# Two tables of sums for a layer's routed experts, and weight loads that wait for their buffers alone

## The chip, the cores and the metric

The kernel runs as one program on one core of a Trainium2 chip. The metric is the device time of one execution in microseconds; the profile is one further execution of the same program, recorded by the hardware profiler. Engines are called TensorE (PE, with its weight loads PEld), VectorE (DVE), ScalarE (ACT), GpSimd (POOL) and SyncE (SP); 16 DMA engines serve them all. SP issues the plain transfers, GpSimd the indirect ones (gathers, scatters, adds by row index).

## The reference

Two layers on x of 4 x 512 tokens of width 512. Layer 0 is a cross attention made of one product with the context, and then a mixture of experts: 64 experts, the 6 best for each token, at most 64 tokens for an expert, plus a shared expert that sees every token. Layer 1 is a retention block and a second mixture. What matters here is the end of layer 0 and the start of layer 1:

```
x = x + cross_attention(layernorm(x), context)
g = x_normed[tokens of e] @ w_gate[e];  u = ... @ w_up[e]      # 512 -> 352, each of 64 experts
y = (silu(g) * u) @ w_down[e]                                  # 352 -> 512
routed[token] += weight * y                                    # each token up to 6 times
x = x + routed + shared(x_normed)
layer 1: layernorm(x), retention, second mixture
```

## The kernel before

**The stages.** `cross_attention` runs first. While it computes, SP also fills the table `total0` in device memory (T + 128 rows of 512 floats) with zeros: 16 transfers of 256 KB from the tile `zeros`. `route0` normalises, chooses the experts, writes the normalised rows to the table `rows` and the lists of tokens to `list0`, and preloads the weights of the first two pairs of experts. `experts_and_shared0` computes the experts. `retention` opens layer 1: its function `layernorm` adds the routed sums to x and normalises, then come the heads. A block ends with a barrier of all engines.

**The experts' stage.** 64 experts are worked off as 32 pairs j. A tile of 128 rows holds 64 tokens of the pair's even expert and 64 of its odd one (M = 64). Weights are in two buffers i = j % 2: `gate_up`, two transfers of 1,408 KB, one for each expert e, with a semaphore of its own for each buffer and expert, `gu_in[i][e]`; and `down` with `down_rest`, 1,024 and 384 KB, with the semaphore `down_in[i]`. Each engine has its own loop over the pairs:

- TensorE: `gate` (both experts' gate and up products), a piece of the shared expert (`shared.tensor`, eight pieces in a unit of 256 tokens: six gate/up pieces, then two down pieces), `turn_h`, `turn_rows` of the next pair, `go_down`.
- ScalarE: silu, the copy of the turned rows, and `store`, which scales the result into the buffer y[i] and signals `y_ready`.
- VectorE: `multiply` (L1521, once a pair), the shared expert's products, the copies of the turned h.
- GpSimd: `gather` fetches the 128 rows of a later pair by index (L1385). `add` waits for all earlier adds, copies the target indices (L1394, L1395), waits for y, and issues two indirect DMAs that add 64 rows each to `total0` (L1403), one for each expert. The queue's order is gather(j + 2), add(j), gather(j + 3), add(j + 1). Both experts of a pair can hold the same token, so both adds can hit the same row of the one table, and the second waits for the first to land (`added`).
- SP: `load_gate_up` and `load_down`, in the order gate_up(j), down(j - 1), gate_up(j + 1), down(j). `load_gate_up` waits for `gated` (the buffer's last reader), then for `gu_in[1 - i][1]`, the last gate_up transfer of the pair before; between its two transfers it waits for `down_in[i]`, the `down` transfers issued before. `load_down` waits for `downed`, its buffer's last reader, and for `gu_in[1 - i][0]`, the first gate_up transfer of the next pair.

**The layernorm of layer 1.** SP fetches `total0` in four batches of 512 rows (1 MB) into the double buffer y; a third and fourth wait until `summed` says that the buffer is free. GpSimd adds y to x tile by tile (16 adds, L389), VectorE takes statistics (L399) and works out mean and root batch by batch (L402 to L408), ScalarE normalises, TensorE turns. At its end SP preloads the retention heads' tables (`preload`). The tile `heads.o` (128 x 16 x 512) is allocated over the whole of retention and first written by the heads.

Of the kernel before, what the change touches and what calls it, by code (L numbers as in the profile page):

```python
# [5 lines left out]
F32 = mybir.dt.float32  # L6
# [8 lines left out]
P = 128  # L15
B = 4
# [91 lines left out]
def cross_attention(pg):  # L108

    nc, x, bank = pg.nc, pg.x, pg.bank  # L110
    with ExitStack() as ctx:
# [59 lines left out]
        with nc.Block() as block:  # L171
            @block.sync
            def _(sp):
                sp.dma_start(pg.const[:], pg.dram["const"]).then_inc(const_in, 16)
                for b in range(B):
                    sp.dma_start(x[:, TB * b:TB * b + TB, :],
                                 pg.dram["x"][b].rearrange("(n p) d -> p n d", p=P)).then_inc(x_in[b], 16)
                for b in range(B):
                    sp.dma_start(c[:, TB * b:TB * b + TB, :],
                                 pg.dram["context"][b].rearrange("(n p) d -> p n d", p=P)).then_inc(c_in[b], 16)  # L180
                sp.dma_start(mask[:], pg.dram["mask"].rearrange("p (b d) -> p b d", b=B)).then_inc(mask_in, 16)
                for layer in range(2):
                    sp.dma_start(pg.dram[f"list{layer}"], pg.dram[f"unused{layer}"]).then_inc(listed, 16)
                sp.wait_ge(zeroed, 1)
                for n in range(NT):
                    sp.dma_start(pg.dram["total0"][n * P:(n + 1) * P, :], zeros[:]).then_inc(listed, 16)
                sp.wait_ge(listed, 32 + 16 * NT)

            @block.gpsimd
            def _(pool):  # L190
# [166 lines left out]
                multiply(NT - 1)  # L357


def layernorm(pg, name, routed, preload):  # L360

    nc, x, bank = pg.nc, pg.x, pg.bank
    with ExitStack() as ctx:
# [7 lines left out]
        tmp = pg.sb(ctx, name + "_tmp", [P, NT])  # L371
        shift = pg.sb(ctx, name + "_shift", [P, NT])
        dve = pg.sem(name + "_dve")
        fetched = [pg.sem(f"{name}_fetched{b}") for b in range(B)]
        summed = pg.sem(name + "_summed")
        var_ready = pg.sem(name + "_var_ready")
        sd_ready = pg.sem(name + "_sd_ready")
        normed = pg.sem(name + "_normed")
# [4 lines left out]
        with nc.Block() as block:  # L383
            @block.gpsimd
            def _(pool):
                for n in range(NT):
                    b = n // TB
                    pool.wait_ge(fetched[b], 16)
                    nc.gpsimd.tensor_tensor(x[:, n, :], x[:, n, :], y[:, b % 2, n % TB, :], ALU.add  # L389
                                            ).then_inc(summed, 1)  # L390

            @block.vector
            def _(v):
                link = Chain(v, dve)
                for b in range(B):
                    four = slice(TB * b, TB * b + TB)
                    for n in range(TB):
                        v.wait_ge(summed, TB * b + n + 1)
                        last = nc.vector.bn_stats(stats[:, n, :], x[:, TB * b + n, :])  # L399
                    link(last)  # L400
                    for n in range(TB):
                        last = nc.vector.bn_aggr(mv[:, TB * b + n, :], stats[:, n, :])  # L402
                    link(last)
                    link(nc.vector.tensor_scalar(var[:, four], mv[:, four, 1], LN_EPS, None, ALU.add))
                    nc.vector.tensor_copy(tmp[:, four], var[:, four]).then_inc(var_ready, 1)
                    v.wait_ge(sd_ready, b + 1)
                    rsqrt_steps(nc, link, rs[:, four], var[:, four], sd[:, four], tmp[:, four])
                    nc.vector.scalar_tensor_tensor(out=shift[:, four], in0=mv[:, four, 0], scalar=-1.0, in1=rs[:, four],  # L408
                                                   op0=ALU.mult, op1=ALU.mult).then_inc(shift_ready, 1)

            @block.scalar
            def _(act):
                def normalise(b):
                    act.wait_ge(var_ready, b + 1)
                    nc.scalar.activation(sd[:, TB * b:TB * b + TB], var[:, TB * b:TB * b + TB],
                                         ACT.Sqrt).then_inc(sd_ready, 1)
                    act.wait_ge(shift_ready, b + 1)
                    for n in range(TB * b, TB * b + TB):
                        if n >= 4:
                            act.wait_ge(turned, n - 3)  # L420
                        nc.scalar.activation(xh[:, n % 4, :], x[:, n, :], ACT.Identity, bias=shift[:, n:n + 1],
                                             scale=rs[:, n:n + 1]).then_inc(normed, 1)

                def copies(b):
                    for n in range(TB * b, TB * b + TB):
                        act.wait_ge(turned, n + 1)
                        nc.scalar.copy(pg.xnT[:, :, n * P:(n + 1) * P],
                                       bank[n % 4][:].rearrange("p (k t) -> p k t", k=KC)).then_inc(copied, 1)

                for b in range(B):  # L430
                    normalise(b)
                    copies(b)

            @block.tensor
            def _(pe):
                for n in range(NT):
                    pe.wait_ge(normed, n + 1)
                    if n >= 4:
                        pe.wait_ge(copied, n - 3)
                    for k in range(KC):  # L440
                        last = nc.tensor.transpose(bank[n % 4][:, k * P:(k + 1) * P], xh[:, n % 4, k * P:(k + 1) * P],
                                                   pg.ident)
                    last.then_inc(turned, 1)

            @block.sync
            def _(sp):
                for b in range(B):
                    if b >= 2:
                        sp.wait_ge(summed, TB * (b - 1))
                    sp.dma_start(y[:, b % 2], routed[b * S:(b + 1) * S, :].rearrange("(n p) d -> p n d", p=P)  # L450
                                 ).then_inc(fetched[b], 16)
                preload(sp)


# [830 lines left out]
def experts_and_shared0(pg, weights, shared):  # L1285
# [9 lines left out]
    with ExitStack() as ctx:  # L1295
# [18 lines left out]
        targets_ready = pg.sem("e0_targets_ready")  # L1314
        rows_in = [pg.sem(f"e0_rows_in{i}") for i in range(2)]
        cleared = pg.sem("e0_cleared")
        added = pg.sem("e0_added")
        sums_done = pg.sem("e0_sums_done")
        row_turned = pg.sem("e0_row_turned")
        xT_ready = pg.sem("e0_xT_ready")  # L1320
# [10 lines left out]
        with nc.Block() as block:  # L1331
            @block.sync
            def _(sp):
                def load_gate_up(j, i):


                    sp.wait_ge(gated, j - 1)
                    sp.wait_ge(gu_in[1 - i][1], (j - 2 + i) * 8 + 16)
                    weights.load_gate_up(sp, j, i, 0)
                    sp.wait_ge(down_in[i], (j - 2 - i) * 16 + 32)  # L1340
                    weights.load_gate_up(sp, j, i, 1)

                def load_down(j, i):
                    sp.wait_ge(downed, j - 1)
                    if not (isinstance(j, int) and j == N - 1):
                        sp.wait_ge(gu_in[1 - i][0], (j + i) * 8 + 16)
                    weights.load_down(sp, j, i)

                lines = dram["list0"].rearrange("(p t) c -> p t c", p=P)
# [26 lines left out]
            def _(pool):  # L1376
# [12 lines left out]

                def add(j, i):  # L1390
                    if not (isinstance(j, int) and j == 0):
                        pool.wait_ge(added, 32 * j)
                    pool.sem_inc(sums_done, 1)
                    nc.gpsimd.tensor_copy(targets[i][:, 0:1], entries[0:M, j, 0:1]).then_inc(targets_ready, 1)  # L1394
                    nc.gpsimd.tensor_copy(targets[i][:, 1:2], second[:, j, 0:1]).then_inc(targets_ready, 1)  # L1395
                    pool.wait_ge(targets_ready, (j + 1) * 2)
                    pool.wait_ge(y_ready, j + 2)
                    pool.sem_inc(waited, 1)
                    for e in range(2):
                        if e:  # L1400
                            pool.wait_ge(added, 32 * j + 16)
                            pool.sem_inc(waited, 1)
                        nc.gpsimd.indirect_dma_start(  # L1403
                            out=dram["total0"],
                            out_offset=bass.IndirectOffsetOnAxis(ap=targets[i][:, e:e + 1], axis=0),
                            in_=y[i][e * M:(e + 1) * M, :], in_offset=None, bounds_check=T + P - 1,
                            compute_op=ALU.add).then_inc(added, 16)


                for i in range(2):  # L1410
# [14 lines left out]
                    add(2 * q + 1, 1)  # L1425
                add(N - 2, 0)
                add(N - 1, 1)
                pool.wait_ge(added, 32 * N)

            @block.tensor  # L1430
            def _(pe):
# [354 lines left out]
def retention(pg):  # L1786

    with ExitStack() as outer:  # L1790
        with ExitStack() as ctx:
            heads = Retention(pg, outer, ctx)
            layernorm(pg, "ln1", routed=pg.dram["total0"], preload=heads.preload)
            retention_heads(pg, ctx, heads)
        with ExitStack() as ctx:
            retention_out(pg, ctx, heads)
# [434 lines left out]
```

## Time and profile before

| | |
|---|---|
| median of 3 runs | 1769.92 us (1763.11 to 1771.04) |
| the profiled execution's own time | 1771.23 us |
| its span, first to last instruction | 1769.5 us |
| mean granted TensorE clock | 0.924 |
| TensorE / VectorE / ScalarE / GpSimd busy | 78% / 29% / 23% / 37% of the span |
| experts of layer 0, first to last product on VectorE | 334.63 to 807.07 us |
| layernorm of layer 1, from the first fetch to the first product of the heads | 835.31 to 880.74 us |

Times of rows are microseconds from the start of the span unless marked ns. In a timeline a row is: start, duration, engine, line, operation, output <- input, count, and in brackets how long the engine sat idle before it and what ended that. Consecutive instructions of one kind are merged into one row with a count. SPq and POOLq are the queues' own instructions, such as the issue of a DMA. A DMA "lands" when its semaphore is raised.

### The profile page before, as it was taken

The numbers are of one execution on the slowest core, as the hardware profiler recorded it, in microseconds if no ns is written. First come the engines' busy times: TensorE is split into PE (matmuls) and PEld (weight loads), VectorE is DVE, ScalarE is ACT, GpSimd is POOL, SyncE is SP. The second block draws the span as 40 slices with busy tenths as digits, with TensorE's granted clock in tenths as the row PEclk, the third lists the DMA queues.
The fourth block names the chain that finished last, engine by engine and source line by source line (L and its number), as shares of the span: only waits on it lengthen the run. The fifth ranks groups of instructions, "written<-read, shape, count | busy, mean of one in ns | idle before, by whom it ended". The sixth has DMA issues, their size and how long they took to land. (4 is left out here: it accounts for less than half of the span.)

```text
span 1769.5 us, 18493 instructions
## 1 busy us (share of the span) xinstructions
PE 1381.3 (78%) x5751; PEld 808.9 (46%) x5753; DVE 512.5 (29%) x1338; ACT 406.3 (23%) x691; POOL 658.5 (37%) x621
## 2 busy tenths in 40 slices
PE   0238998688888888884499899789568888988895
PEld 0016765344443443441355477566334444444442
DVE  7886672001000001000511366456301111111110
ACT  3532230011111111110433211222012222222221
POOL 0660677223222322322440244046424444444442
PEclk9968999799989999997599999889889999999998
DMA  8006310499989899992421000752465445545443
GB/s 320 0 0 251 143 49 1 149 344 324 315 303 323 320 314 331 315 308 47 176 85 49 12 1 1 286 134 63 112 123 94 79 90 92 82 86 85 86 59 42
DMA packets 86970, 265.13 MB, mean 150 GB/s; under 512 B 26700, under 2 KB 29516, under 8 KB 73312
## 3 DMA queue, kind: packets, MB, share of 16 engines
q1 hardware_dynamic: 56176, 209.50, 33.3%
q0 software_dynamic: 30720, 54.69, 17.5%
q8 instruction: 40, 0.66, 0.2%
q14 instruction: 34, 0.28, 0.1%
HBM read 219.96 MB, written 48.69 MB: 152 GB/s over the span
## 5 line engine op out<-in xcount | busy, mean ns | idle before, releaser
L1628 POOL DMA_INDIRECT out<-x_res,e_entries x80 | 125.9, 1574 | 261.5 <-DMA out<-x_res,e_entries 192.8
L1665 PE MATMUL bank<-e_gate_up,x_res 128*128 x640 | 222.0, 490 | 0.8 <-ACT x_res L1711 0.8
L1403 POOL DMA_INDIRECT total<-e_y,e_targets x64 | 91.8, 1434 | 251.4 <-DMA total<-e_y,e_targets 206.2
L1685 PE MATMUL bank<-e_down,x_res 96*128 x320 | 153.8, 603 | 15.4 <-DMA e_down<-in_down 14.8
L1447 PE MATMUL bank<-e_gate_up,e_xT 128*64 128x352 f32 x1024 | 159.9, 465 | 0.7 <-ACT e_xT L1489 0.7
L497 PE MATMUL bank<-r_xnT,s_gate_up 128*128 128x256 f32 (+2 forms) x640 | 150.8, 394 | 3.9 <-DVE x_res L529 3.9
L1665 PEld LDWEIGHTS bank<-e_gate_up,x_res 128*128 128x128 f32 x640 | 116.4, 192 | 66.0 <-issue 3.2
L497 PEld LDWEIGHTS bank<-r_xnT,s_gate_up 128*128 128x128 f32 (+2 forms) x640 | 114.3, 182 | 36.1 <-issue 8.7
L506 PE MATMUL bank<-s_down,s_hT 128*128 128x512 f32 (+2 forms) x256 | 120.4, 611 | 10.3 <-DVE s_hT L524 10.3
L622 POOL DMA_INDIRECT list<-r_entries,r_slots x96 | 94.6, 986 | 82.6 <-DVE r_entries L845 54.3
L1521 DVE TENSOR_TENSOR e_h<-e_silu,bank 128x352 f32<-128x352 f32 x32 | 16.7, 522 | 347.5 <-ACT e_silu L1493 347.5
L1447 PEld LDWEIGHTS bank<-e_gate_up,e_xT 128*64 128x64 f32 x1024 | 77.7, 139 | 86.7 <-issue 71.8
L1653 PE MATMUL bank<-const,x_res 128*128 128x128 f32 x320 | 52.9, 289 | 60.2 <-DMA x_res<-rows,e_entries 60.0
L978 POOL DMA_INDIRECT list<-r_entries,r_slots x64 | 63.9, 998 | 95.5 <-DVE r_slots L1187 76.9
L1748 DVE COPY x_res<-bank 96x256 f32<-96x256 f32 x80 | 33.6, 420 | 214.4 <-PE bank L1675 214.4
L1619 POOL DMA_INDIRECT x_res<-rows,e_entries x80 | 83.7, 1046 | 26.6 <-issue 23.9
L1742 DVE TENSOR_TENSOR x_res<-x_res,bank 128x192 f32<-128x192 f32 x80 | 28.4, 354 | 217.0 <-ACT x_res L1717 217.0
L497 PE MATMUL bank<-e_s_xT,s_gate_up 128*128 128x256 f32 (+1 forms) x384 | 88.9, 384 | 0.0
L1466 PE MATMUL bank<-e_down,e_hT 128*64 128x512 f32 x256 | 77.3, 733 | 13.6 <-DVE e_hT L1527 13.6
L1653 PEld LDWEIGHTS bank<-const,x_res 128*128 128x128 f32 x320 | 34.8, 142 | 106.7 <-DMA x_res<-rows,e_entries 104.5
L1685 PEld LDWEIGHTS bank<-e_down,x_res 96*128 96x128 f32 x320 | 55.5, 193 | 55.8 <-issue 55.5
L1723 ACT ACTIVATE x_res<-bank,e_entries 128x512 f32<-128x512 f32 x80 | 55.0, 687 | 110.1 <-PE bank L1685 110.1
(271 smaller groups left out, 1897.6 us busy)
## 6 DMA issues: line engine op xcount, KB each, us to landing
e_gate_up<-in_gate_up SPq DMA_DIRECT2D x64, 1408.0 KB, 8.1
e_down<-in_down SPq DMA_DIRECT2D x32, 1024.0 KB, 7.2
e_down_rest<-in_down_rest SPq DMA_DIRECT2D x32, 384.0 KB, 9.0
e_gate_up<-in_gate_up SPq DMA_DIRECT2D x16, 768.0 KB, 17.7
rows<-r_normed SPq DMA_DIRECT2D x32, 256.0 KB, 5.0
e_down<-in_down SPq DMA_DIRECT2D x16, 384.0 KB, 14.1
x_res<-in_x SPq DMA_DIRECT2D x4, 1024.0 KB, 9.1
xa_context<-in_context SPq DMA_DIRECT2D x4, 1024.0 KB, 14.5
```

Of the source, the lines that this page charges most:

```text
L497: last = nc.tensor.matmul(bank[5 + c % 2][0:w, half * UNIT:(half + 1) * UNIT], self.gate_up[:, k, half * self.width + o:half * self.width ...
L506: last = nc.tensor.matmul(bank[7 - t][:], self.hT[0:w, c, t * P:(t + 1) * P], self.down[0:w, c, :], start=(c == 0), stop=(c == n - 1))
L622: nc.gpsimd.indirect_dma_start(out=dram["list0"], out_offset=bass.IndirectOffsetOnAxis(ap=slots[:, n, k:k + 1], axis=0), in_=entries[:, n, ...
L978: nc.gpsimd.indirect_dma_start(out=dram["list1"], out_offset=bass.IndirectOffsetOnAxis(ap=slots[:, n, k:k + 1], axis=0), in_=entries[:, n, ...
L1403: nc.gpsimd.indirect_dma_start(out=dram["total0"], out_offset=bass.IndirectOffsetOnAxis(ap=targets[i][:, e:e + 1], axis=0), in_=y[i][e * M ...
L1447: last = nc.tensor.matmul(bank[half][r, 0:W], xT[:, k, r], gate_up[:, i, e, k, half * W:(half + 1) * W], start=(k == 0), stop=(k == KC - 1))
L1466: last = nc.tensor.matmul(bank[4][r, :], hT[0:w, c, r], rhs, start=(c == 0), stop=(c == len(parts) - 1))
L1619: nc.gpsimd.indirect_dma_start(out=rows[j % ROWS], out_offset=None, in_=dram["rows"], in_offset=bass.IndirectOffsetOnAxis(ap=entries[:, j, ...
L1628: nc.gpsimd.indirect_dma_start(out=total, out_offset=bass.IndirectOffsetOnAxis(ap=entries[:, j, 0:1], axis=0), in_=y[j % 2], in_offset=Non ...
L1653: last = nc.tensor.transpose(bank[4][:, k * P:(k + 1) * P], rows[j % ROWS][:, k * P:(k + 1) * P], pg.ident)
L1665: last = nc.tensor.matmul(bank[j % 2][:, 0:2 * W], xT[j % 2][:, k, :], gate_up[:, bass.ds(e * (KC * 2 * W) + k * 2 * W, 2 * W)], start=(k ...
L1685: last = nc.tensor.matmul(bank[6 + j % 2][:], hT[0:w, c, :], down[:, bass.ds(e * (NP * D) + c * D, D)], start=(c == 0), stop=(c == NP - 1))
```

## The change

There are now two tables, `total0_0` for even and `total0_1` for odd experts of a pair. Each has its zeros, its semaphore `added[e]` and its own indirect add; `add` waits for the earlier adds to both tables, but the second add no longer waits for the first. The layernorm fetches both tables: the first into y, the second into `heads.o` (`spare`); GpSimd adds the first to x as before, VectorE the second, and `summed` now counts VectorE's adds. The three waits of `load_gate_up` and `load_down` for the landing of other transfers are gone.

```
                 sp.wait_ge(zeroed, 1)
-                for n in range(NT):
-                    sp.dma_start(pg.dram["total0"][n * P:(n + 1) * P, :], zeros[:]).then_inc(listed, 16)
-                sp.wait_ge(listed, 32 + 16 * NT)
+                for e in range(2):
+                    for n in range(NT):
+                        sp.dma_start(pg.dram[f"total0_{e}"][n * P:(n + 1) * P, :], zeros[:]).then_inc(listed, 16)
+                sp.wait_ge(listed, 32 + 32 * NT)
...
-                    pool.wait_ge(fetched[b], 16)
+                    pool.wait_ge(fetched[b][0], 16)
                     nc.gpsimd.tensor_tensor(x[:, n, :], x[:, n, :], y[:, b % 2, n % TB, :], ALU.add
-                                            ).then_inc(summed, 1)
+                                            ).then_inc(first_summed, 1)
...
                     for n in range(TB):
+                        v.wait_ge(fetched[b][1], 16)
+                        v.wait_ge(first_summed, TB * b + n + 1)
+                        nc.vector.tensor_tensor(x[:, TB * b + n, :], x[:, TB * b + n, :], spare[:, TB * b + n, :], ALU.add
+                                                ).then_inc(summed, 1)
                         v.wait_ge(summed, TB * b + n + 1)
                         last = nc.vector.bn_stats(stats[:, n, :], x[:, TB * b + n, :])
...
                     if b >= 2:
                         sp.wait_ge(summed, TB * (b - 1))
-                    sp.dma_start(y[:, b % 2], routed[b * S:(b + 1) * S, :].rearrange("(n p) d -> p n d", p=P)
-                                 ).then_inc(fetched[b], 16)
+                    for e, to in enumerate((y[:, b % 2], spare[:, TB * b:TB * b + TB, :])):
+                        sp.dma_start(to, routed[e][b * S:(b + 1) * S, :].rearrange("(n p) d -> p n d", p=P)
+                                     ).then_inc(fetched[b][e], 16)
...
                     sp.wait_ge(gated, j - 1)
-                    sp.wait_ge(gu_in[1 - i][1], (j - 2 + i) * 8 + 16)
                     weights.load_gate_up(sp, j, i, 0)
-                    sp.wait_ge(down_in[i], (j - 2 - i) * 16 + 32)
                     weights.load_gate_up(sp, j, i, 1)
 
                 def load_down(j, i):
                     sp.wait_ge(downed, j - 1)
-                    if not (isinstance(j, int) and j == N - 1):
-                        sp.wait_ge(gu_in[1 - i][0], (j + i) * 8 + 16)
                     weights.load_down(sp, j, i)
...
                 def add(j, i):
                     if not (isinstance(j, int) and j == 0):
-                        pool.wait_ge(added, 32 * j)
+                        for e in range(2):
+                            pool.wait_ge(added[e], 16 * j)
+                            pool.sem_inc(waited, 1)
...
                     for e in range(2):
-                        if e:
-                            pool.wait_ge(added, 32 * j + 16)
-                            pool.sem_inc(waited, 1)
                         nc.gpsimd.indirect_dma_start(
-                            out=dram["total0"],
+                            out=dram[f"total0_{e}"],
                             out_offset=bass.IndirectOffsetOnAxis(ap=targets[i][:, e:e + 1], axis=0),
                             in_=y[i][e * M:(e + 1) * M, :], in_offset=None, bounds_check=T + P - 1,
-                            compute_op=ALU.add).then_inc(added, 16)
+                            compute_op=ALU.add).then_inc(added[e], 16)
...
-            layernorm(pg, "ln1", routed=pg.dram["total0"], preload=heads.preload)
+            layernorm(pg, "ln1", routed=[pg.dram[f"total0_{e}"] for e in range(2)], spare=heads.o,
+                      preload=heads.preload)
```

## Rows read from the trace of the kernel before

**Rows 1.** Table by stretches (clock, DMA share, GB/s last): the experts' stage.

```profile
373.00:792.50 419.50, 357.47 (x1786) 185.40 (x1785) 41.30 (x109) 54.88 (x102) 119.88 (x160) 0.93 0.93 319
...
360.00:386.00 26.00, 24.42 (x138) 14.79 (x137) 3.26 (x9) 4.41 (x9) 7.13 (x9) 1.00 1.00 345
```

**Rows 2.** The same table in steps of 20 us: windows of full DMA share.

```profile
580.00:600.00 20.00, 14.69 (x77) 8.59 (x79) 2.42 (x7) 2.71 (x5) 4.45 (x6) 0.95 1.01 375
620.00:640.00 20.00, 16.05 (x88) 10.19 (x86) 2.94 (x8) 2.96 (x6) 5.42 (x9) 0.98 1.01 354
660.00:680.00 20.00, 17.00 (x77) 7.09 (x75) 1.73 (x4) 2.34 (x4) 5.15 (x7) 0.91 1.01 336
```

**Rows 3.** Timeline of VectorE: its product, once a pair (pairs 0, 4, 7, 8, 31).

```profile
334.63 0.52 DVE L1521 TENSOR_TENSOR e_h<-e_silu,bank 128x352 f32<-128x352 f32 x1 [28.12 <-ACT e_silu L1493]
...
385.68 0.52 DVE L1521 TENSOR_TENSOR e_h<-e_silu,bank 128x352 f32<-128x352 f32 x1 [8.13 <-ACT e_silu L1493]
...
435.90 0.52 DVE L1521 TENSOR_TENSOR e_h<-e_silu,bank 128x352 f32<-128x352 f32 x1 [8.31 <-ACT e_silu L1493]
450.40 0.52 DVE L1521 TENSOR_TENSOR e_h<-e_silu,bank 128x352 f32<-128x352 f32 x1 [8.13 <-ACT e_silu L1493]
...
807.07 0.52 DVE L1521 TENSOR_TENSOR e_h<-e_silu,bank 128x352 f32<-128x352 f32 x1 [8.13 <-ACT e_silu L1493]
```

**Rows 4.** Waits of TensorE, 331 to 817 us (total, times, longest).

```profile
PE bank L1435 <- DMA e_rows<-rows,e_ids: 52.6, 14, 6.6
```

**Rows 5.** Waits of GpSimd, 400 to 840 us.

```profile
POOL total L1403 <- DMA total<-e_y,e_targets: 191.5, 29, 8.5
```

**Rows 6.** Timeline of GpSimd: adds to the table of sums.

```profile
607.11 1.46 POOL L1403 DMA_INDIRECT total<-e_y,e_targets  x1 [0.87 <-POOL e_targets L1395]
615.87 1.41 POOL L1403 DMA_INDIRECT total<-e_y,e_targets  x1 [7.29 <-DMA total<-e_y,e_targets]
...
623.46 1.46 POOL L1403 DMA_INDIRECT total<-e_y,e_targets  x1 [0.88 <-POOL e_targets L1395]
631.87 1.41 POOL L1403 DMA_INDIRECT total<-e_y,e_targets  x1 [6.95 <-DMA total<-e_y,e_targets]
```

**Rows 7.** Timeline of SP: `down` of pairs 2 and 4.

```profile
353.20 0.33 SPq L1275 DMA_DIRECT2D e_down<-in_down  x1
...
380.75 0.33 SPq L1275 DMA_DIRECT2D e_down<-in_down  x1
```

**Rows 8.** All instructions of L1403, the adds: time from issue to landing.

```profile
DMA to landing us min/median/max: 3.6/7.0/9.9
```

**Rows 9.** The page's DMA issues (count, KB each, median us to landing).

```profile
e_down_rest<-in_down_rest SPq DMA_DIRECT2D x32, 384.0 KB, 9.0
```

**Rows 10.** Timeline of GpSimd: the last pair's adds.

```profile
817.85 1.43 POOL L1403 DMA_INDIRECT total<-e_y,e_targets  x1 [3.01 <-ACT e_y L1498]
822.35 1.41 POOL L1403 DMA_INDIRECT total<-e_y,e_targets  x1 [3.07 <-DMA total<-e_y,e_targets]
```

**Rows 11.** Timelines of SP, VectorE and TensorE: layernorm of layer 1 and after.

```profile
835.31 15.80 SPq L450 DMA_DIRECT2D ln_routed<-total  x4
...
874.57 0.16 DVE L408 SCALAR_TENSOR_TENSOR ln_shift<-ln_mv,ln_rs 128x4 f32<-128x4 f32 x1
...
880.74 5.71 PE L1868 MATMUL bank<-rt_cT,rt_wh 128*128 128x512 f32 x8 [1.43 <-POOL rt_ones L1840]
```

**Rows 12.** All instructions of L405 and of L2047 (ns min/median/max, first, last).

```profile
L405 DVE COPY ln_tmp<-ln_var x4: 170/676/1189, 848.4 to 871.3; 128x4 f32<-128x4 f32 x4
...
L2047 DVE TENSOR_TENSOR ro_xn_low<-xnT,ro_xn_high x16: 684/692/1783, 1003.2 to 1095.8; 128x512 fp32r<-128x512 f32 x16
```

**Rows 13.** Table by stretches: the start of the span.

```profile
0.00:44.00 44.00, 0.00 (x0) 0.00 (x0) 34.73 (x76) 13.82 (x21) 0.73 (x5) 1.00 0.87 322
44.00:88.00 44.00, 8.50 (x32) 3.84 (x33) 37.00 (x30) 24.45 (x16) 27.77 (x16) 1.00 0.00 0
```

**Rows 14.** Timeline of SP: the zero writes.

```profile
18.47 17.64 SPq L186 DMA_DIRECT2D total<-xa_zeros  x16
```

More of the change, by code:

```diff
@@ L357, in _, with layernorm @@
                 multiply(NT - 1)
-def layernorm(pg, name, routed, preload):
+def layernorm(pg, name, routed, spare, preload):
     nc, x, bank = pg.nc, pg.x, pg.bank
@@ L373, in layernorm @@
         dve = pg.sem(name + "_dve")
-        fetched = [pg.sem(f"{name}_fetched{b}") for b in range(B)]
-        summed = pg.sem(name + "_summed")
+        fetched = [[pg.sem(f"{name}_fetched{b}_{e}") for e in range(2)] for b in range(B)]
+        first_summed, summed = pg.sem(name + "_first_summed"), pg.sem(name + "_summed")
         var_ready = pg.sem(name + "_var_ready")
@@ L1316, in experts_and_shared0 @@
         cleared = pg.sem("e0_cleared")
-        added = pg.sem("e0_added")
+        added = [pg.sem(f"e0_added{e}") for e in range(2)]
         sums_done = pg.sem("e0_sums_done")
@@ L1427, in _ @@
                 add(N - 1, 1)
-                pool.wait_ge(added, 32 * N)
+                for e in range(2):
+                    pool.wait_ge(added[e], 16 * N)
             @block.tensor
@@ L2225 @@
         dram[f"list{layer}"] = nc.dram_tensor(f"list{layer}", (slots, 2), I32).ap()
-    dram["total0"] = nc.dram_tensor("total0", (T + P, D), F32).ap()
+    for e in range(2):
+        dram[f"total0_{e}"] = nc.dram_tensor(f"total0_{e}", (T + P, D), F32).ap()
     dram["out"] = nc.dram_tensor("out", (T + P, D), F32, kind="ExternalOutput").ap()
```

## The prediction

> **What bounds the kernel now.** I read the table by stretches first, then the longest waits inside the stage that the diff touches, then GpSimd's timeline there. The first layer's experts run from 331 to 817 us as 32 pairs. In the long stretch from 373 to 792.5 us TensorE is busy 85% of the time and the DMA engines 93% [rows 1]; of its 20 us windows seven have a full DMA share, at 336 to 375 GB/s, the middle one 354 [rows 2]. Nothing idles much, and the question is which of three loops is the longest.
>
> TensorE: the start of VectorE's product marks one pair. From the first to the last of the 32 are 472.44 us, 31 intervals of 15.24 us. The first four, undisturbed, are 12.76 us each; an interval is 14.5 us where the shared expert's piece woven into it is one of the two down pieces, seven of the 31 [rows 3]. TensorE alone would need 24 x 12.76 + 7 x 14.5 = 408 us. Most of the missing 64 us are waits for gathered rows, 52.6 us in 14 waits; for a weight it does not wait once [rows 4].
>
> GpSimd: its 191.5 us of waits are for its own additions to land [rows 5]. The timeline shows a chain that closes on itself: the even expert's add issues (1.46 us) and takes 7.29 us to land, only then may the odd one's issue (1.41 us); that lands, two copies (0.35 us) and a wait (0.88 us) follow, and the next pair's first add starts 16.35 us after this one's [rows 6]. The gather of a later pair's rows stands in this queue behind the second add. Two landings per pair set the pace, and TensorE feels them as late rows.
>
> DMA: 319 GB/s over 419.5 us [rows 1] and 27 pairs is 4.96 MB a pair. Early on, before the chain has fallen behind, SP issues `down` of three pairs 27.55 us apart, 13.8 us a pair [rows 7].
>
> **Part 1: two tables, the odd add no longer waits.** A pair then costs GpSimd 1.46 + 1.41 us of issues, one landing, and 0.35 + 0.88 us. A landing is 3.6 to 9.9 us after the issue, median 7.0 [rows 8]: the chain is 11.1 us at the median, 14.0 at the longest. The two adds share a queue, so I take the upper half, 13 us. The added waits and increments have no row; between nothing and the 0.88 us of a wait that releases at once, I take nothing, since 13 stays under the bound below either way. A gather issues right behind the pair's adds and is needed over one interval later, which covers a landing of 9.9: the 52.6 us of row waits go. Late next are the weights.
>
> **Part 2: loads wait for their buffers only.** SP loses three waits for earlier loads to land. All four transfers of a pair (two of gate_up, `down` and its rest) then stand in the queue together. This removes bubbles, not bytes: the 4.96 MB stay. At the 345 GB/s of the full stretch [rows 1] that is 14.4 us a pair, at the middle window's 354 it is 14.0, at the best's 375 it is 13.2 [rows 2]; SP's intervals say 13.8 [rows 7]. I take 14.1, longer than TensorE's mean of 13.2 and GpSimd's 13: DMA becomes the bound. `down` of pair 4 issues at 380.75 us [rows 7]; pair 31's would follow 27 x 14.1 us later, at 761.5. It lands some 10 us later (the median of its rest is 9.0 [rows 9], and here the engines are full), and the last product takes 3 us, so TensorE ends near 774.5 instead of 816.3 (the last store to y starts there, its add issues at 817.85 [rows 10]): **-42 us** (13.8: -50; 14.4: -34). If bubbles stay and the pace is 14.9, it is -20.
>
> The last pair's adds overlap too: now they issue at 817.85 and 822.35 us, the second would at 819.3 [rows 10]: **-3 us** before the barrier.
>
> **Part 3: the second fetch and add in the layernorm.** The fetches issue from 835.31 us on, VectorE's last batch ends at 874.73, the first retention matmul starts at 880.74 [rows 11]. VectorE is the chain, a batch in some 7 us. It gets 16 adds of two SBUF operands. Nearest row: the subtraction of ro_xn_high from xnT, same shape, two SBUF operands: 0.68 us at best, 1.78 at worst [rows 12]. Undisturbed, three batches take 4 x 0.75 us more and the first, hidden behind the fetch, some 1 us: +10. But a four-element copy takes 0.17 us at best and 1.19 at worst, here where GpSimd adds [rows 12]: the two engines hold each other up. If 12 of the adds lose half a microsecond and the third and fourth fetch come later too (they wait for VectorE's sum now), it is +17. I take **+13**. By the page "SBUF — State Buffer" of the Trainium skill (under Two separate sides), a VectorE operation with two SBUF inputs and a GpSimd one that reads SBUF exclude each other for a whole instruction; by that the estimate would be the +17, and the copy's 1.19 us agrees.
>
> The retention weights' loads issue behind these fetches, from 851.1 us on now [rows 11], then some 12 us later; the first use is at 880.74 and moves as well. Cost 0; with no cover, those 12 us.
>
> **Part 4: 16 more zero writes of 256 KB** follow the first 16, whose issues take 17.64 us, to 36.1 [rows 14]. From 44 to 88 us DMA moves nothing [rows 13], and nobody reads the tables before the experts. Cost 0; without that cover 18 us.
>
> **Sum.** -42 - 3 + 13 = -32 us on a profiled execution of 1771.23 us (span 1769.5), 1739 us. That execution lies 1.3 us above the runs' median of 1769.92, so the median forecast is 1738 us.
>
> **Rivals.**
> 1. TensorE becomes the bound. With no waits between them the loads could run faster than now: the inputs in the first 44 us moved 322 GB/s at a share of 0.87, 370 at full [rows 13], and at 375 the pace is TensorE's own 13.2. Then the stage shrinks by the 64 us: -64 - 3 + 13 = -54, 1716 us. Against it: six of the seven full windows stay at or under 359. The page "DMA: Bandwidth & Descriptors" of the Trainium skill (Bandwidth) has 425 GB/s for one core alone in 16 MB transfers; no window of this stage comes near. Chance 0.15.
> 2. Little is left: a pace of 14.9 (-20), -3, and +17 in the layernorm: -6 us, 1764. A share of 0.93 leaves 7% of the 15.5 us, 1.1 us a pair [rows 1], and any bubble comes off that. Chance 0.12.
> 3. Slower: small transfers drown behind the deeper queue of loads. An add lands in 3.07 us when no weights flow [rows 10] and in 7 when they do [rows 6], so it waits behind some load already. Behind all of a pair's bytes, 14 us, it would land after 17 us and GpSimd's chain would be 21. It decides where the second add lands 11.1 us or later after its issue: the pace is back at 15.2 and the layernorm's +13 remains, 1780 us; at 12.5 us the pace is 16.6, +42 - 3 + 13, 1822. For it: the removed waits are what keeps few loads queued. Against it: the landing of 6.95 us that ends at 631.87 [rows 6] lies in a window of share 1.01 [rows 2], no longer than the others. Chance 0.11. The same page (Queues, rings and completion order) says that an engine takes turns between queues packet by packet; by that, depth alone costs nothing and the 7 us stay.
>
> **Numbers.** My case has 0.6: 1738, own range 1727 to 1756 (pace 13.8 with +10; 14.4 with +17). The remaining 0.02 I leave to a cost that I don't see. The range takes in rivals 1 and 2, and leaves out rival 3: 1712 to 1764. Within 0.5% (9 us) this measurement can hardly tell from no change. Faster 0.77 (my case, rival 1 and the last bit), same 0.12, slower 0.11.
>
> **What would show it.** Right: VectorE's products every 14 us with DMA share 0.97 or more from 373 us on; no row waits, but short waits of TensorE for gate_up or down loads; the second add's issue right behind the first; TensorE's last expert product at 770 to 780 us; 52 to 58 us instead of 45 from the first fetch to the first retention matmul. Wrong: a share under 0.95 with TensorE waiting for weights (small bubbles, rival 2), landings of 11 us or more with GpSimd waiting (rival 3), an interval of 13.2 us (rival 1), or a layernorm that costs nothing or over 20 us.

## The result and the profile after

The changed kernel takes 1707.47 us (median of 4 runs, 1703.69 to 1711.64) against 1769.86: a ratio of 0.9656 (taken over all runs of both, 95% interval 0.9619 to 0.9692), 62 us less. The forecast was 1738, its range 1712 to 1764; the measured time lies below it. The profiled execution took 1704.70 us (span 1702.9), 66.6 us less in its span than that of before. Cut into stretches by the rows that answer to [rows 3] and [rows 11]:

| stretch | before | after | change | forecast |
|---|---|---|---|---|
| start to pair 0's product | 334.63 | 334.00 | -0.6 | 0 |
| pair 0's product to pair 31's | 472.44 | 408.01 | -64.4 | -42 |
| pair 31's product to the layernorm's first fetch | 28.24 | 25.53 | -2.7 | -3 |
| first fetch to the heads' first product | 45.43 | 50.97 | +5.5 | +13 |
| from there to the end | 888.8 | 884.4 | -4.3 | 0 |

The timeline of VectorE after, where [rows 3] has that of before (pairs 0, 3, 31; its line is now L1523):

```profile
334.00 0.52 DVE L1523 TENSOR_TENSOR e_h<-e_silu,bank 128x352 f32<-128x352 f32 x1 [27.95 <-ACT e_silu L1495]
...
372.40 0.52 DVE L1523 TENSOR_TENSOR e_h<-e_silu,bank 128x352 f32<-128x352 f32 x1 [8.31 <-ACT e_silu L1495]
...
742.01 0.52 DVE L1523 TENSOR_TENSOR e_h<-e_silu,bank 128x352 f32<-128x352 f32 x1 [8.13 <-ACT e_silu L1495]
```

Pair 0 to pair 31 is 13.16 us a pair, TensorE's own pace of the forecast (408 / 31). The table by stretches has the DMA engines at 372 GB/s for 357 us on end; in [rows 1] it was 319, and 345 in the full stretch:

```profile
373.00:730.00 357.00, 336.55 (x1789) 183.02 (x1788) 41.27 (x108) 54.95 (x102) 120.16 (x161) 1.00 1.02 372
```

The granted TensorE clock, the number behind the busy times, was 0.93 in [rows 1] and is 1.00 here. In the experts' stage of before, where TensorE waited for rows, the clock stood at its lower level (1.2 GHz) for 58 us, and single down products, 0.59 us otherwise, took up to 1.12 us; after, it never fell. So the 64 us are the 52.6 us of row waits of [rows 4] and some 12 us more, for which the products at half the clock are the likely source. The forecast did not name them, but its TensorE pace of 12.76 us came from pairs at the upper level (2.4 GHz) and so held them already.

TensorE's waits, 331 to 760 us, beside [rows 4]: the one row is VectorE's copy of h, once a pair. GpSimd's waits beside [rows 5]: it now waits longest for y, the work itself.

```profile
PE bank L1468 <- DVE e_hT L1529: 24.6, 32, 1.2
```

```profile
POOL total L1404 <- ACT e_y L1500: 158.7, 31, 15.8
POOL e_targets L1398 <- DMA total<-e_y,e_targets: 91.1, 31, 7.8
```

GpSimd's timeline, where [rows 6] had a landing between the two adds; then all adds' landings, beside [rows 8]:

```profile
567.46 1.46 POOL L1404 DMA_INDIRECT total<-e_y,e_targets  x1 [6.62 <-ACT e_y L1500]
569.22 1.41 POOL L1404 DMA_INDIRECT total<-e_y,e_targets  x1 [0.31 <-issue]
```

```profile
DMA to landing us min/median/max: 3.5/6.5/9.0
```

The row waits are gone, the second add follows the first 1.76 us later, and with a deeper queue of loads the adds land no later than before (median 6.5 us, 7.0 in [rows 8]).

### The profile page after: what moved, and what is told of

It reads as the page before. It is cut to its first block and busy times, and to the rows that moved or that the text cites. A ratio compares the mean times of both kernels' runs of the same rounds, so it can differ in the third digit from the quotient of the medians.

```text
span 1702.9 us, 18485 instructions
## 1 busy us (share of the span) xinstructions
PE 1358.9 (80%) x5753; PEld 805.8 (47%) x5753; DVE 522.1 (31%) x1354; ACT 406.8 (24%) x691; POOL 662.8 (39%) x621
## 5 line engine op out<-in xcount | busy, mean ns | idle before, releaser
L1667 PEld LDWEIGHTS bank<-e_gate_up,x_res 128*128 128x128 f32 x640 | 116.8, 193 | 66.6 <-issue 4.2
L1523 DVE TENSOR_TENSOR e_h<-e_silu,bank 128x352 f32<-128x352 f32 x32 | 16.7, 521 | 282.9 <-ACT e_silu L1495 282.9
L1468 PE MATMUL bank<-e_down,e_hT 128*64 128x512 f32 x256 | 62.0, 603 | 24.6 <-DVE e_hT L1529 24.6
```

The source lines that it names most:

```text
L1468: last = nc.tensor.matmul(bank[4][r, :], hT[0:w, c, r], rhs, start=(c == 0), stop=(c == len(parts) - 1))
L1667: last = nc.tensor.matmul(bank[j % 2][:, 0:2 * W], xT[j % 2][:, k, :], gate_up[:, bass.ds(e * (KC * 2 * W) + k * 2 * W, 2 * W)], start=(k ...
```

## The experiments

The numbers a pair below are between VectorE's products of pairs 3 and 31, 28 intervals, where the loads are in their rhythm (after: 13.20 us; before: 15.5). GB/s are those of the stretch from 373 to 730 us.

### The two halves of the change

`tables_only`: the change, with SP's three waits put back (in `load_gate_up` and `load_down` of the changed kernel).

```
+                    sp.wait_ge(gu_in[1 - i][1], (j - 2 + i) * 8 + 16)
                     weights.load_gate_up(sp, j, i, 0)
+                    sp.wait_ge(down_in[i], (j - 2 - i) * 16 + 32)
                     weights.load_gate_up(sp, j, i, 1)
...
+                    if not (isinstance(j, int) and j == N - 1):
+                        sp.wait_ge(gu_in[1 - i][0], (j + i) * 8 + 16)
                     weights.load_down(sp, j, i)
```

> The two tables and the layernorm of the change, with SP's three waits of the kernel before kept. Theory A (SP's waits hold the DMA engines back as soon as the chain of adds is gone, as in the first four pairs of before, where down loads were 13.8 us apart): the pairs come every 13.8 to 14.4 us, the last product on VectorE near 765 to 780 us, 1725 to 1745 us in all. Theory B (the one table was the whole obstacle): 13.2 us a pair like the changed kernel, 1707 us.

Measured: 1734.05 us, ratio 0.9762 (0.9723 to 0.9801), 14.36 us a pair. Its table row and SP's longest waits, 373 to 730 us:

```profile
373.00:730.00 357.00, 317.34 (x1652) 174.70 (x1651) 38.28 (x101) 50.71 (x94) 111.42 (x150) 0.98 0.99 345
```

```profile
SPq L1278 <- DMA e_down_rest<-in_down_rest: 127.6, 25, 6.7
SPq L1352 <- DMA e_gate_up<-in_gate_up: 71.7, 17, 6.7
SPq L1344 <- DMA e_gate_up<-in_gate_up: 58.0, 23, 3.3
```

Theory A holds: the forecast's 345 GB/s and 14.1 to 14.4 us fit a kernel in which SP waits for landings. The share reads 0.99, the same as in the changed kernel within 0.03, at a rate that is 7% lower.

`loads_only`: the kernel before with the three waits taken out, the one table kept.

> The kernel before with SP's three waits removed and nothing else changed: one table, two landings in a row. Theory A and B both say that the chain of adds stays the bound: about 15.2 us a pair, 1770 us within 0.5%. The deep-queue theory (an add waits behind all queued loads) says landings of 11 us and more, 19 us a pair, 1850 us or more. If landings get shorter with the queue (the changed kernel has a median of 6.5 instead of 7.0 us), a pair costs 1 us less, 1740 us.

Measured: 1760.56 us, ratio 0.9915 (0.9877 to 0.9953), 15.47 us a pair, 315 GB/s, TensorE's row waits 42.0 us between 340 and 720 us, median landing 7.2 us. The chain of adds sets the pace whatever SP does, and the landings did not get longer: rival 3 is refuted. The ratio is 0.8% below one, while the profiled execution shows the stage as long as before (471.4 us from pair 0 to 31). But that execution, at 1769.70 us, was the longest of the eight, so it can't show where the some 13 us of the median come from; this stays open.

The stage from pair 0 to pair 31, 472.4 us before, takes 440.4 with the tables alone, 471.4 with the loads alone and 408.0 with both: 32 and 1 us for the halves, 64 for the whole. The loads' half is worth something only once the chain of adds is gone.

### What bounds each version: TensorE made lighter, bytes taken away

`light_before`, `light_after`, `light_tables_only`, `light_again`: half of the gate and up products left out in `gate`, all bytes kept. TensorE's undisturbed first pairs then come 2.4 us closer (10.28 us for 12.65).

```
-                        for k in range(KC):
+                        for k in range(KC // 2):
...
-                                                        start=(k == 0), stop=(k == KC - 1))
+                                                        start=(k == 0), stop=(k == KC // 2 - 1))
```

> The kernel before with half of the gate and up products left out, TensorE 2.5 us lighter a pair. If GpSimd's chain of two landings is its bound, the pairs stay at 15.2 us within 0.4. If TensorE had a part in it, they come at 14.5 us or less.

> The changed kernel with half of the gate and up products left out (half of the rows of the contraction), so that TensorE needs 2.5 us less a pair, 10.7 us; all bytes move as before. It shows what the DMA engines can carry. If 372 GB/s is their limit the pairs stay at 13.2 to 13.3 us. If the limit is the packets' own time at its floor (12.65 us a pair, worked out from the median packet times of the trace of before) the pairs come every 12.7 us. If they come at 10.7 to 11.5 us the engines were far from their limit. The forecast of 345 to 354 GB/s as the limit would need 14.1 us and is already contradicted.

> As the kernel with two tables and SP's waits kept, with the same half of the gate and up products left out. Theory A: the DMA engines set the pace at 13.8 to 14.4 us and TensorE's lighter load changes nothing against the kernel with the full products. Theory B: the same pace as the changed kernel with the light products.

| kernel | us a pair | GB/s | granted clock, 373 to 730 us |
|---|---|---|---|
| light_before | 15.44 | 317 | 0.84 |
| light_after | 13.79 | 360 | 0.89 |
| light_tables_only | 14.06 | 351 | 0.89 |

`light_before` confirms the reading of before: 2.4 us less of TensorE's work change nothing, its row waits grow from 42.5 to 84.9 us (340 to 720 us). `light_tables_only` falls into theory A's range, 0.3 us under `tables_only`, so TensorE may have had a small part there. Beside `light_after` it also shows that the three waits have no fixed price: they cost 0.27 us a pair here and 1.16 with TensorE's full work. `light_after` answered as none of its three cases: with less work TensorE's stage got longer, 417.6 us against 408.0. So the changed kernel was run beside it on one chip:

> The changed kernel unchanged, on the chip on which the next three run. 13.2 us a pair, 0.966 of the kernel before. If some pairs wait for weights here, the DMA engines' limit lies right at TensorE's pace and differs a little between chips.

> The kernel with half of the gate and up products left out once more, beside the changed kernel on the same chip. Theory C (the DMA engines' own limit is 360 GB/s, 13.8 us a pair, and 372 on the other chip was a faster chip): both kernels show the same rate here. Theory D (a TensorE that waits for weights makes the loads less efficient: it frees buffers in an uneven rhythm): 13.8 us and 360 GB/s here against 13.2 us and 372 GB/s in the changed kernel on the same chip.

Measured: 13.18 us a pair and 373 GB/s for the changed kernel (1709.57 us, ratio 0.9637, 0.9579 to 0.9696), 13.90 us and 357 GB/s for the light one. Theory C falls, the chip is the same; D stands as to what happens. TensorE's waits of the light one (340 to 720 us):

```profile
PE bank L1468 <- DMA e_down_rest<-in_down_rest: 36.1, 10, 5.8
PE bank L1468 <- issue: 23.4, 7, 6.6
```

These are 17 waits of 3.5 us on average; the second row has no releaser in the profile, but stands at the same instruction. Between the waits its buffers come free in an uneven rhythm (in many pairs 10.3 and 16.4 us in turn), and the DMA engines move 4% less. The record has one thing more that differs: the granted clock, 1.00 in the changed kernel, is 0.89 here. During the longer waits it falls to its lower level for 3 to 7 us, and the down products behind a wait can take almost twice their time:

```profile
594.98 1.94 PE L1468 MATMUL bank<-e_down,e_hT 128*64 128x512 f32 x8 [1.49 <-DVE e_hT L1529]
...
609.09 3.68 PE L1468 MATMUL bank<-e_down,e_hT 128*64 128x512 f32 x8 [4.53 <-DMA e_down_rest<-in_down_rest]
```

So a long wait for weights costs TensorE the wait and some 2 us of slow products behind it, which makes the rhythm still more uneven. No run separates the clock, the rhythm and the rate: why the engines move 4% less stays open.

`small_rest`: the changed kernel with a cut load. `early_turn`: a candidate that takes away TensorE's last wait. `early_turn_small`: both.

```
-        sp.dma_start(self.down_rest[:, i], self.dram["down_rest0"][j]).then_inc(self.down_in[i], 16)
+        columns = slice(0, D if isinstance(j, int) and j < 2 else 64)
+        sp.dma_start(self.down_rest[:, i, :, columns], self.dram["down_rest0"][j][:, :, columns]
+                     ).then_inc(self.down_in[i], 16)
```

```
-                        shared.tensor(pe, u + UNITS0, r, s_xT, s_xT_in, u * 16 + 16)
-                        turn_h(j)
+                        shared.tensor(pe, u + UNITS0, r, s_xT, s_xT_in, u * 16 + 16, between=lambda: turn_h(j))
...
                         multiply(j)
-                        shared.vector(v, u + UNITS0, r)
                         copy_hT(j)
+                        shared.vector(v, u + UNITS0, r)
```

> The changed kernel, but from the third pair on down_rest's load fetches 64 of its 512 columns (48 KB for 384 KB), so a pair moves 7% fewer bytes; the products then use stale weights there. If TensorE alone sets the pace of the changed kernel, the pairs stay at 13.2 us. If the DMA engines still held it back a little, the pairs come up to 0.3 us faster, never more, since VectorE's copy and TensorE's products add up to 12.8 to 13.2.

> A candidate. In each pair TensorE turns h between the two halves of the shared expert's piece instead of after it, and VectorE copies it before the shared expert's product, so that the down product no longer waits 0.75 us for the copy. TensorE alone would need 12.4 us a pair, 24 us less in all. If the DMA engines have no room left beyond 13.2 us, nothing is gained and short waits for weights appear (1707 us, or 10 us more if theory D holds); if they have room, the pairs come every 12.4 to 12.8 us, 1683 to 1695 us.

> The candidate with the cut load of down_rest (64 of 512 columns, 7% fewer bytes, stale weights in those products). If bytes are what holds the candidate, this one runs at TensorE's 12.4 us a pair; if not, at the same pace as the candidate.

| kernel | us | us a pair | GB/s |
|---|---|---|---|
| small_rest | 1714.85 (one run) | 13.17 | 348 |
| early_turn | 1706.13, ratio 0.9616 (0.9558 to 0.9674) | 13.20 | 373 |
| early_turn_small | 1685.04 (one run) | 12.56 | 364 (373 to 715 us, since its stage ends at 724) |

Fewer bytes alone change nothing: TensorE sets 13.2 us. A shorter TensorE loop alone changes nothing either, and now it waits for weights. These are TensorE's waits of `early_turn` (340 to 720 us); the first row names no releaser, but falls to 2.2 us in `early_turn_small`:

```profile
PE bank L1472 <- issue: 15.0, 14, 1.6
PE bank L1472 <- DMA e_down_rest<-in_down_rest: 5.1, 5, 1.3
```

Only both together are faster, 12.56 us. The changed kernel stands where the two bounds meet: TensorE 13.2, the DMA engines in an even rhythm 13.2 as well (theory D's 10 us more did not come here, where the waits are 1.6 us at most and the clock stays at 1.00). `early_turn` beats the changed kernel by 3 us on the same chip, which its runs (1702.51 to 1716.33) cannot tell from nothing.

### Which of SP's waits costs the rate

`down_waits`: the changed kernel with only the wait ahead of `load_down` put back; `gate_up_waits`: with only the other two.

> The changed kernel with one of SP's three waits put back, the one that holds the down load until the next pair's first gate_up load has landed. If each stop costs the engines a gap of some 0.3 to 0.4 us (three stops cost 1.0 to 1.2 us a pair), one costs a third: 13.3 to 13.6 us a pair, up to 0.02 of it hidden under TensorE's 13.2. If its place is what matters (TensorE waits for down loads in the run with all three) it is 14 us or more.

> The changed kernel with the other two waits put back, those of the gate_up loads (for the previous pair's second gate_up load, and for the down load before). If gaps add up by their number: 13.6 to 14.0 us a pair. If the down load's wait was the one that cost: 13.2 us.

Measured: 13.90 us at 356 GB/s and 13.59 us at 360, one run each (1728.99 and 1724.80 us, 1777.65 for the kernel before beside them). Above the 13.20 without waits that is 0.70 for the one and 0.39 for the two; their sum 1.09 is near the 1.16 of all three. The losses about add up, but not by number: the stop ahead of the down load costs more than the other two together. My expectations had it the other way round in size. With one run each this is weak: the unchanged experts' code took 13.37 us a pair in one other run (`no_second_add` below), 0.17 above the 13.20. The 0.70 stands clear of that, the 0.39 less so. TensorE waits for `down_rest` in both (6.4 and 5.3 us), so part of it may be theory D's rhythm; that isn't separated.

### The layernorm

`no_second_add` leaves out VectorE's 16 adds of the second table, which is still fetched; a bare increment of the semaphore stands in the place of each.

```
-                        nc.vector.tensor_tensor(x[:, TB * b + n, :], x[:, TB * b + n, :], spare[:, TB * b + n, :], ALU.add
-                                                ).then_inc(summed, 1)
+                        v.sem_inc(summed, 1)
```

> The changed kernel without VectorE's 16 adds of the second table (fetched, not added). If these adds and their meetings with GpSimd's are the price of the second table, the stage from first fetch to the heads' first product goes back from 51.0 to 45 to 46.5 us. If the additional 4 MB of fetches were the price, it stays over 49.

Measured: from 773.32 to 818.18 us, 44.9. So the 4 MB of fetches cost nothing, and the adds 6 us. (The whole, 1711.19 us in its one run, is no shorter than the changed kernel, since its experts' stage took 412.8 us and not 408.0.) The rows of the changed kernel's adds (ns, min/median/max), VectorE's and GpSimd's:

```profile
L401 DVE TENSOR_TENSOR x_res<-x_res,rt_o x16: 672/858/1522, 775.8 to 808.8; 128x512 f32<-128x512 f32 x16
```

```profile
L390 POOL TENSOR_TENSOR x_res<-x_res,ln_routed x16: 1254/1670/1732, 773.1 to 802.0; 128x512 f32<-128x512 f32 x16
```

Alone they take 0.67 and 1.25 us; next to one another 1.03 and 1.67. The timeline shows what happens in such a meeting:

```profile
776.73 1.71 POOL L390 TENSOR_TENSOR x_res<-x_res,ln_routed 128x512 f32<-128x512 f32 x1
777.96 1.03 DVE L401 TENSOR_TENSOR x_res<-x_res,rt_o 128x512 f32<-128x512 f32 x1
...
783.41 1.25 POOL L390 TENSOR_TENSOR x_res<-x_res,ln_routed 128x512 f32<-128x512 f32 x1
783.50 1.19 DVE L409 TENSOR_SCALAR ln_var<-ln_mv 128x4 f32<-128x4 f32 x1
```

GpSimd's add ends at 778.44 us and VectorE's at 778.98. All eight VectorE adds that start under one of GpSimd's end 0.55 us after its end, and the small step at 783.50, 0.17 us of work, ends 0.03 us after it. So they wait for GpSimd's whole add and work behind it, and lose what was left of it when they started. Not every instruction is held: VectorE's statistics, which run under the same adds, keep their 0.69 to 0.70 us.

`first_summed` lets the third and fourth fetch wait for GpSimd's add alone.

```
-                        sp.wait_ge(summed, TB * (b - 1))
+                        sp.wait_ge(first_summed, TB * (b - 1))
```

> The changed kernel, with the third and fourth fetch of the layernorm waiting for GpSimd's add (the only reader of the buffer y) instead of VectorE's. The fetches leave 4 and 7 us earlier. If VectorE is the chain there, the stage (50.97 us from the first fetch to the heads' first product) gets 1 to 3 us shorter, since less of GpSimd's work meets VectorE's; if the fetches are the chain, 5 us or more. 1705 us, not to be told from the changed kernel by the clock.

Measured: 1717.17 us, ratio 0.9638 (0.9594 to 0.9681) on its chip; the stage takes 52.3 us, not less. The fetches did leave earlier, but GpSimd's adds then ran on under the first batch's small steps on VectorE, from `ln_var` at 786.13 to `ln_shift` at 792.43, 6.3 us where the changed kernel has 2.7 (783.50 to 786.17). The meeting of the two engines was moved, not taken away.

## Why the prediction was wrong

**What bounded before.** Right: two landings in a row. `light_before` and `loads_only` show it from two sides.

**Part 1, two tables.** Right: the row waits are gone and GpSimd waits for y. Its chain of 13 us was not reached, the adds land in 6.5 us. Its sum also counts something twice: a landing in [rows 8] is counted from the start of the issue and holds the second issue's 1.41 us already. Nothing hung on that.

**Part 2, the size of the DMA engines' pace: here it failed.** "At the 345 GB/s of the full stretch that is 14.4 us a pair ... I take 14.1": the engines' limit was read from windows in which the share stood at 1.00 while the three waits were still in place. "This removes bubbles, not bytes" was right and was not followed: the rate with the bubbles was taken for the rate without. With the waits the figure holds (`tables_only`, 14.36 us, 345 GB/s); without them it is 13.2 us and 372 GB/s, and there TensorE is a bound too. That is 0.9 us x 27 pairs, 24 us, and it accounts for the 22 us that this term was short. The share could not have warned me: it is 0.99 with the waits and 1.02 without. The best window of before, 375 GB/s [rows 2], was nearer to what came than the mean. That is partly luck: single windows of 20 us reach 396 GB/s in the changed kernel, whose mean is 372.

**Rival 1** was the case that came: TensorE's pace, the stage shorter by 64 us, forecast 64. It was given 0.15 and 1716 us; with the layernorm's measured +5.5 in place of +13 it says 1708.5. The page "DMA: Bandwidth & Descriptors" of the Trainium skill (Where 436 GB/s comes from) has HBM bind such transfers at some 358 GB/s, the bandwidth of two cores halved. Here one core ran alone and held 372 for 357 us, so for it this is no limit. The 425 GB/s that the prediction cites for a core alone were not reached in any 20 us step of the stage.

**Part 3, the layernorm:** mechanism right, size off by 7.5 us. GpSimd and VectorE do hold each other up, and for a whole instruction, the wording from which the prediction had its +17: each VectorE add that starts under one of GpSimd's ends after it. The copy's 1.19 us agrees with it, though that copy has one input in SBUF and not two. But it loses only the rest of that add, and only 8 of VectorE's 16 adds were lengthened (1.02 to 1.52 us against 0.67 to 0.69 for the other 8), 3.3 us in all where the +17 took 6. The price of the part is 5.5 us against my +10 to +17. The larger miss is what I did not subtract. In the stage of before GpSimd's adds held nine of VectorE's small steps (up to 1.30 us for 0.17, the copy of [rows 12] among them), 8.2 us in all; after, three, 3.1 us. VectorE's waits for ScalarE's root fell from 4.8 to 1.1 us. So the new adds took the place of waits that were there already.

**Rival 2** (little left) did not come. **Rival 3** (slower): refuted by `loads_only`, landings of 7.2 us behind an unthrottled queue. By the page "DMA: Bandwidth & Descriptors" of the Trainium skill (Queues, rings and completion order) an engine takes turns between queues. The landings agree in so far as their median does not follow the depth of the queue: it is 8.8 us in `tables_only` with SP's waits, 6.5 in the changed kernel without them, and 9.0 in `light_after`, also without. What does set it was not shown.

**The last pair and the zero writes:** -2.7 against -3, and no cost of the second table's zeros, as forecast. The -4.3 us after the layernorm were not forecast. Nothing of the change lies there, and the same code took 883.6 to 892.6 us from the heads' first product to the end in the other profiled executions with TensorE's full work, so the difference of 888.8 and 884.4 is scatter.

## What to carry to other kernels

A busy share of 1.00 doesn't say that the DMA engines are at their limit as long as the queue that feeds them waits for landings: ask what the rate is when nothing stops it; the mean of the full windows is the rate with the stops. When two bounds lie close, a change that lifts one alone gains up to the other and no further; take work away from each in turn, and then from both, to see which is which. Putting a second add on VectorE beside GpSimd's costs both, so price the meeting and not only the instruction, and subtract the meetings that the kernel before had already.

## What the runs showed of the hardware

- With TensorE's full work the same bytes moved at 345 GB/s with three waits for landings a pair, at 356 to 360 with one or two, and at 372 to 373 with none, all at a share of 0.99 to 1.02.
- TensorE with 2.4 us less work a pair made its stage 10 to 13 us longer (417.6 against 408.0; 420.4 against 407.3 on one chip), at 357 to 360 GB/s. Its granted clock was 0.89 there and 1.00 with the full work.
- After a wait of 4.53 us eight down products took 3.68 us, after one of 1.49 us 1.94.
- A VectorE add that starts under a GpSimd add ends 0.55 us after it (8 of 8); a VectorE step of 0.17 us took 1.19; VectorE's statistics kept their 0.69 to 0.70 us.
- An indirect add of 64 rows lands in 3.5 to 3.7 us at best; beside the weights its median was 3.9 us (`small_rest`) to 9.3 (`light_again`), 6.5 in the changed kernel.
